# Output normalise steps moved to ScalarE, residual and output additions to VectorE

**Profile.** The page is one execution under the profiler, slowest core; times in us unless marked ns, Lnnn a source line. Parts: engine busy times, 40 slices in busy tenths (PEclk is TensorE's granted clock), DMA queues, the critical chain, the costliest instruction groups (busy, mean ns, idle before and its releaser), DMA issues. The chain is left out here.

```text
span 1318.8 us, 20450 instructions
## 1 busy us (share of the span) xinstructions
PE 1189.7 (90%) x7888; PEld 373.0 (28%) x7888; DVE 672.4 (51%) x1256; ACT 1123.4 (85%) x1340; POOL 138.9 (11%) x154
## 2 busy tenths in 40 slices
PE   0885999999999999999999999999999999986794
PEld 0442222222222222222222222222222222254563
DVE  5575344464445444543344446556545533016987
ACT  2473899999999999999989999999999999957572
POOL 3232010001000100000000000000200000120113
PEclk9997899999999999999999999999999999998898
DMA  5133011111111111101100001100100000000003
GB/s 185 37 86 86 25 33 32 33 32 34 32 32 32 34 32 32 32 27 29 32 24 19 22 24 28 32 28 28 29 27 25 25 24 2 1 0 0 1 21 107
DMA packets 32669, 45.03 MB, mean 34 GB/s; under 512 B 5122, under 2 KB 24698, under 8 KB 32572
## 3 DMA queue, kind: packets, MB, share of 16 engines
q1 hardware_dynamic: 32275, 43.46, 11.1%
q10 hardware_dynamic: 296, 0.27, 0.1%
HBM read 31.00 MB, written 12.58 MB: 33 GB/s over the span
## 5 line engine op out<-in xcount | busy, mean ns | idle before, releaser
L604 ACT ACTIVATE work<-ps 128x1024 f32<-128x1024 f32 x1024 | 973.9, 1023 | 63.9 <-PE ps L1449 60.2
L1462 PE MATMUL ps<-work,v_head 128*32 128x512 f32 x4096 | 546.4, 605 | 0.4 <-ACT work L604 0.4
L1449 PE MATMUL ps<-q_three,k_three 64*128 64x512 f16 x2048 | 395.7, 387 | 30.7 <-ACT work L604 18.1
L895 DVE TENSOR_REDUCE group_max<-ps 128x2 f32<-128x1024 f32 x256 | 312.9, 1224 | 194.4 <-PE ps L1321 194.4
L1449 PEld LDWEIGHTS ps<-q_three,k_three 64*128 64x128 f16 x2048 | 98.1, 93 | 601.1 <-ACT work L604 487.4
L1462 PEld LDWEIGHTS ps<-work,v_head 128*32 128x32 f32 x4096 | 80.6, 108 | 129.3 <-issue 116.0
L1321 PE MATMUL ps<-group_sums,q_three 48*128 48x512 f16 x512 | 99.4, 386 | 9.4 <-DVE group_sums L890 5.8
L1112 DVE COPY oT<-ps 128x512 f32<-128x512 f32 x32 | 22.1, 689 | 132.0 <-PE ps L1462 130.2
L377 POOL TENSOR_TENSOR v_head<-v_sb,one_col 128x256 f32<-128x256 f32 x32 | 19.6, 613 | 547.4 <-PE ps L1462 547.4
L1261 PE MATMUL ps<-ident_sb,token 128*128 128x128 f32 x104 | 15.5, 298 | 50.7 <-DVE token L816 38.5
L902 DVE TENSOR_SCALAR shift_row<-ps 16x128 f16<-16x128 f32 x32 | 8.9, 279 | 73.4 <-PE ps L1328 73.4
(11 more groups left out here) (183 smaller groups left out, 852.3 us busy)
## 6 DMA issues: line engine op xcount, KB each, us to landing
k_three<-k_parts SPq DMA_DIRECT2D x62, 128.0 KB
q_three<-q_parts SPq DMA_DIRECT2D x62, 128.0 KB
x_sb<-in_x SPq DMA_DIRECT2D x8, 512.0 KB, 8.5
out<-y_sb SPq DMA_DIRECT2D x8, 512.0 KB, 2.9
k_three<-k_parts SPq DMA_DIRECT2D x62, 64.0 KB
q_parts<-parts SPq DMA_DIRECT2D x16, 240.0 KB, 4.9
k_parts<-parts SPq DMA_DIRECT2D x16, 240.0 KB, 6.0
k_three<-k_parts SPq DMA_DIRECT2D x62, 60.0 KB
```

The lines of the kernel that those rows point to most:

```text
L604: nc.scalar.activation(probs[:, (g * KB + kb) % PROBS, :].rearrange("p (f a q) -> p f a q", f=2, a=2)[:, :, half, :], ps[:, half * 2:half ...
L895: nc.vector.tensor_reduce(group_max[:, g % 2, :, pair], ps[:, bank:bank + 2, :], AX_X, ALU.max).then_inc(s_gmax, 1)
L1449: last = nc.tensor.matmul(ps[:, half * 2 + n, :], kT[g % 3][rows, kb * P:(kb + 1) * P], qT[g % 3][rows, half * CT:(half + 1) * CT], start= ...
L1462: last = nc.tensor.matmul(ps[c * VW:(c + 1) * VW, 6 + g % 2, :], v_head[:, g % 2, kb, :], probs[:, (g * KB + kb) % PROBS, c * CT:(c + 1) * ...
```

**Starting point.**

| what | value |
|---|---|
| time, median of 3 | 1319.48 us (1318.28 to 1323.26) |
| the profiled execution | 1320.62 us, its span 1318.8 us |
| TensorE / VectorE / ScalarE / GpSimd busy | 90% / 51% / 85% / 11% |
| GpSimd output additions (L440), 128x1024 | 7, mean 2454 ns |
| VectorE output addition (L1193), 128x1024 | 1, 1.22 us |
| VectorE normalise of y_sb (L1036), 128x256 | 32, mean 660 ns |
| VectorE normalise of token (L1036), 128x256 | 16, mean 407 ns |

**Reference program.**

```python
def _layernorm(x, axis=-1, eps=1e-05):
    m = jnp.mean(x, axis=axis, keepdims=True)
    v = jnp.var(x, axis=axis, keepdims=True)
    return (x - m) / jnp.sqrt(v + eps)
...
x_prev = jnp.concatenate([jnp.zeros((B, 1, C), x.dtype), x[:, :-1, :]], axis=1)
xr = mu_r * x + (1.0 - mu_r) * x_prev
xk = mu_k * x + (1.0 - mu_k) * x_prev
r = jax.nn.sigmoid(jnp.einsum('btc,dc->btd', xr, W_r))
k = jnp.einsum('btc,dc->btd', xk, W_k)
k_act = jnp.square(jax.nn.relu(k))
out = r * jnp.einsum('btc,dc->btd', k_act, W_v)
...
x = L0_attn_x
x = x + _layernorm(_L0_attn_ref(_layernorm(x, axis=-1), ...), axis=-1)
x = x + _layernorm(_L0_ffn_ref(_layernorm(x, axis=-1), ...), axis=-1)
```

**Change tried.** The attention residual of chunks 4 and 5 goes from GpSimd to VectorE, behind `gated(1)`. The 8 output normalise steps go from VectorE to ScalarE, as one activation per block with `scale = rstd` and `bias = -mean * rstd`; VectorE works out the bias in one small instruction. All 8 output additions stand on VectorE. The SyncE queue waits on one semaphore for the stores.

```diff
             for c in range(BC + 2, CHUNKS):
                 pool.wait_ge(e_tr, c - 1)
                 gather(c).then_inc(e_token, 1)
-            for c in range(BC, BC + X1_POOL):
-                residual(c)
-
-
-            for c in range(OUT_POOL):
-                pool.wait_ge(f_norm, c + 1)
-                nc.gpsimd.tensor_tensor(blocks(y_sb, c * CB, CB), blocks(y_sb, c * CB, CB),
-                                        blocks(x_sb, c * CB, CB), ALU.add).then_inc(f_out_pool, 1)
-
 
         @block.scalar
         def _(act):
...
                 after(act, f_o, c - 1)
                 nc.scalar.activation(vT[:, c % 2, :, :], ps[:, 0:2, :], ACT.Sigmoid).then_inc(f_sig, 1)
 
+            def finish(c):
+
+                act.wait_ge(f_scale, c + 1)
+                for j in range(CB):
+                    blk = c * CB + j
+                    last = nc.scalar.activation(y_sb[:, blk, :], y_sb[:, blk, :], ACT.Identity,
+                                                scale=sc["rstd"][:, blk:blk + 1], bias=sc["less"][:, blk:blk + 1])
+                last.then_inc(f_norm, 1)
+
             act.wait_ge(s_omu, 1)
             act.wait_ge(s_pv, HEADS * KB)
             to_xT(0)
...
                     token_norm(3, 2 * CB)
                 if c == 4:
                     to_xT(5)
+                if c == BC + 1:
+                    for n in (0, 1, 2):
+                        finish(n)
                 if c == BC + 2:
                     token_norm(2, 2 * CB)
+                    for n in (3, 4, 5):
+                        finish(n)
                 if c == BC + 3:
                     token_norm(CHUNKS - 2, CB)
+                    finish(CHUNKS - 2)
             token_norm(CHUNKS - 1, CB)
+            finish(CHUNKS - 1)
 
 
         @block.vector
...
 
             def x1_stats(c):
                 b, cc = c // BC, c % BC
-                if b == 0 or cc < X1_POOL:
+                if b == 0:
                     dve.wait_ge(e_x1, c + 1)
                 layer_stats(x_sb, e_bn1, c)
 
...
                 dve.wait_ge(f_o, c + 1)
                 layer_stats(y_sb, f_bn, c)
 
-            def finish(c):
-
-                normalise(lambda j: y_sb[:, c * CB + j, :], y_sb, c).then_inc(f_norm, 1)
-                if c < OUT_POOL:
-                    return
+            def out_scale(first, n):
+
+                wait_answer()
+                cols = slice(first * CB, (first + n) * CB)
+                link(nc.vector.reciprocal(sc["rstd"][:, cols], sc["sd"][:, cols]))
+                nc.vector.scalar_tensor_tensor(sc["less"][:, cols], sc["mean"][:, cols], -1.0, sc["rstd"][:, cols],
+                                               ALU.mult, ALU.mult).then_inc(f_scale, n)
+
+            def add_out(c):
+
                 dve.wait_ge(f_norm, c + 1)
                 nc.vector.tensor_tensor(blocks(y_sb, c * CB, CB), blocks(y_sb, c * CB, CB),
                                         blocks(x_sb, c * CB, CB), ALU.add).then_inc(f_out, 1)
...
             attention_norm(6)
             attention_norm(7)
             gated(1)
+            add_x(4)
+            add_x(5)
             x1_stats(4)
             x1_stats(5)
             ask_sd(2, e_bn1, 6, 2 * CB)
...
             gated(4)
             mix(6)
             ask_sd(0, f_bn, BC)
-            take_rstd(0)
-            for c in (0, 1, 2):
-                finish(c)
+            out_scale(0, BC)
             mix(7)
             gated(5)
             ask_sd(2, f_bn, 6, 2 * CB)
-            finish(3)
+            for c in (0, 1, 2):
+                add_out(c)
             gated(6)
-            take_rstd(2, 2 * CB)
+            out_scale(BC, 2)
             ask_sd(6, f_bn, 7, CB)
-            finish(4)
-            finish(5)
+            add_out(3)
+            add_out(4)
             gated(7)
             ask_sd(CHUNKS - 1, f_bn, CHUNKS, CB)
-            take_rstd(CHUNKS - 2, CB)
-            finish(CHUNKS - 2)
-            take_rstd(CHUNKS - 1, CB)
-            finish(CHUNKS - 1)
+            out_scale(CHUNKS - 2, 1)
+            add_out(5)
+            out_scale(CHUNKS - 1, 1)
+            add_out(CHUNKS - 2)
+            add_out(CHUNKS - 1)
 
 
         @block.tensor
```

More of the change, by code:

```diff
@@ L50 @@
 ROOT_STEPS = 3
-X1_POOL = 2
-OUT_POOL = 7
 SERVED = H
@@ L133, in sandwich @@
               ("sd", "rstd", "ss", "y0", "z", "t", "u", "w", "d", "d0", "inn", "f", "a", "dn", "mean", "var", "m2", "lo",
-               "hi", "shift", "scale", "arg", "inv", "tmp")}
+               "hi", "shift", "scale", "arg", "inv", "tmp", "less")}
         ps = ctx.enter_context(nc.psum_tensor("ps", [P, 8, CT], F32))
@@ L171, in sandwich @@
         f_r, f_sig, f_kv, f_o, f_bn, f_norm = map(sem, ("f_r", "f_sig", "f_kv", "f_o", "f_bn", "f_norm"))
-        f_out_pool, f_out = map(sem, ("f_out_pool", "f_out"))
+        f_scale, f_out = map(sem, ("f_scale", "f_out"))
         s_done = sem("s_done")
@@ L320, in _ @@
             for c in range(CHUNKS):
-                if c < OUT_POOL:
-                    sp.wait_ge(f_out_pool, c + 1)
-                else:
-                    sp.wait_ge(f_out, c - OUT_POOL + 1)
+                sp.wait_ge(f_out, c + 1)
                 sp.dma_start(out_blocks[:, c * CB:(c + 1) * CB, :],
```

**After the run.**

| kernel | median | range |
|---|---|---|
| before | 1319.48 us | 1318.28 to 1323.26 |
| with the change | 1331.94 us | 1326.44 to 1332.29 |

A forecast was written before the change was run, and what follows sets the result against it. The last 95 us were taken as one chain through VectorE, ScalarE and TensorE, no engine full, bound by order; -1.5 + 6.3 = 4.8 us, less 0.3 for smaller items, gave 1324 us, range 1319 to 1328.5.

The forecast's parts named there:

- First step: Attention residual of chunks 4 and 5: VectorE frees about 4.1 us, pays two additions of 1.22 us, chain keeps 1.5 us gained.
- Second step: ScalarE's twelve normalise steps ahead of chunk 7's copies: 0.38 us each, 4.6 together, k of chunk 7 starting where it did.
- Third step: Normalise of chunks 4 and 5 ahead of chunk 7's relu and square: value product 5.5 us later, 6.3 us net loss.
- Fourth step: Kernel end: last normalise shrinks from 3.42 us to 1.5, last root waits behind chunk 6's normalise; together about nothing.
- smaller items: Deduction of 0.3 us from the summed loss, for items the prediction did not name.
- The strongest way against the forecast: Way to no loss: TensorE keeps its rate and the first gain reaches 3 us undiminished by two additions, giving 1320 us.

**Why the prediction was wrong.**

The forecast was 1324 us with a range of 1319 to 1328.5, with no change beyond 0.5% as the likeliest case; measured were 1331.94 us, a ratio of 1.0075 (1.0058 to 1.0092).

**The main cause, outright.** The change put the output normalise steps into ScalarE's order ahead of work that TensorE waits for. The costliest are those of chunks 4 and 5: ScalarE waits 6.31 us for their scale and works 4.04 us on them, with relu and square of chunk 7 behind them, so the last value product began 5.75 us after TensorE had run out of work. With those eight steps moved behind the last gate, and with them only the addition of chunk 4, which needs their result, the work being unchanged, the ratio to the kernel before fell from 1.0075 to 0.9999 (0.9983 to 1.0015). Moving the additions to VectorE is not the cause: with the normalise steps back on VectorE and every addition there the kernel took 1316.92 us against 1322.79 before, ratio 0.9957.

**First step, the attention residual: the gain was right, its survival was not.** The forecast was 4.1 us freed on VectorE, 2.4 paid for two additions, 1.5 us kept (these two terms give 1.7). The traces show 4.1 (the eight normalise steps went from 4.70 us to 2.67, the mix behind them from 4.81 to 2.73), 2.47 and 1.6. But "which the chain carries on" failed: TensorE had gone idle for 4.25 us instead of 1.56, and the eight transposes of chunk 4, on the chain, took 1.97 us at a granted clock of 0.50 instead of 1.09 at 1.00. Only 0.7 us was left. The 4.1 us come from GpSimd's idleness. At the end of the kernel before, four normalise steps on VectorE took 3.42 us beside this GpSimd addition of 2.34 us, and the four of another chunk, just ahead of it, 1.38 us:

```profile
1309.28 1.38 DVE L1036 TENSOR_SCALAR y_sb<-y_sb,sc_mean,sc_rstd 128x256 f32<-128x256 f32 x4
...
1310.73 2.34 POOL L440 TENSOR_TENSOR y_sb<-y_sb,x_sb 128x1024 f32<-128x1024 f32 x1 [2.54 <-DVE y_sb L1036]
```

The Trainium skill (SBUF — State Buffer, Who interferes with whom) says that of a VectorE instruction in a mode with two ports and a GpSimd instruction the one that issues first holds the shared ports for its whole length, and the other is blocked. The trace agrees: 2.04 us were lost beside an addition of 2.34.

**Second step, the twelve steps of chunks 0 to 2: this is the step that failed.** The forecast had 0.38 us each, 4.6 us, and hence a k product of chunk 7 that starts where it did and costs nothing more. The twelve took 5.99 us, 0.50 each; the product started 1.6 us later, as counted from the mix of chunk 6, behind an idle 3.93 us instead of 2.37, and took 6.74 us instead of 5.40, at a granted clock of 0.54 (1291.9 to 1298.7 us) instead of 0.68 (1288.7 to 1294.1). So a term entered as nothing was 2.9 us. The estimate had taken a step of 512 columns (0.64 us) down to 0.38 for 256, which leaves 0.12 us for all that does not grow with the columns. In the trace that part is larger: the step of 512 columns, with a scale per row, has a mean of 710 ns, and the new one of 256 columns, with a scale and a bias per row, 588 ns. The Trainium skill (ScalarE: Activation LUTs, What ACT_TABLE_LOAD costs) gives 186 ns + 0.833 ns per column, 93 ns more for each operand per row, and an overlap of 93 ns; for 256 columns and two such operands that makes an estimate of 585 ns, 0.49 us from start to start. The trace agrees, with its 588 ns and 5.99 us for twelve.

With only these twelve steps moved behind the gate of chunk 6, the stage (from the start of chunk 2's token step to the end of the last addition) took 117.5 us instead of 123.8, so a step that looked free against the old, GpSimd-slowed chain in fact held the chain back by some 6 us against what the freed VectorE made possible.

**Third step, the eight steps of chunks 4 and 5: right in mechanism and nearly in size.** Forecast: last value product 5.5 us later, 2 us more at TensorE's lower rate, less 1.2 us of slack ahead of gated(7) on VectorE, 6.3. Measured between the two traces: 5.9 us more between the start of chunk 6's value product and that of chunk 7's, 5.59 us for the latter instead of 3.62, less 1.2 of slack, 6.7 in all. The eight steps took 4.04 us instead of the 3.0 that 0.38 us each would make.

**Fourth step, the end: right in sum.** Forecast was that the last normalise gets shorter (3.42 us to 1.5), that the last root waits behind chunk 6's normalise, and that the two cancel. Between gated(7) and the last addition the distance is 8.61 us after and 8.54 before. The last normalise took 2.07 us on ScalarE, and the root did start right behind chunk 6's, at 1322.76 us.

**The sum.** Forecast -1.5 + 0 + 6.3 - 0.3 = 4.5. Measured on the same scale: -0.7 + 2.9 + 6.7 + 0.1 = 9.0, and the ratio gives 9.9 with an interval of 7.7 to 12.1. The 0.3 us for smaller items rested on no row. Of the 4.5 us missed, about 2.2 are TensorE's rate (0.9 at the transposes, 1.3 at the k product), 1.6 the later start of the k product, 0.4 the third step and 0.3 the rebate. The 1.3 at the k product is in part chance: with the same order up to there and the same idle 3.93 us the product took 5.30 us in another trace, no more than before the change. Two of the seven runs with the change, at 1326.44 us, lie inside the forecast's range; no trace shows where they gained. The strongest way against the forecast that was named, a rate that stays high, went the other way round.

**What to carry to other kernels.**

Price a move between engines by place before amount: an instruction whose input comes late holds back every later one on an in-order engine, and here eight steps of 0.5 us in the wrong place cost 6.7 of the 9.0 us that the stage grew. Ahead of the move, list what stands behind each inserted step and who waits for it; with these eight and the twelve of chunks 0 to 2 put behind the gates, the ratio to the kernel before was 0.9987 (0.9974 to 1.0001). Ask also what half of a change does alone: taking the additions off GpSimd, with the normalise left on VectorE, was a gain of 0.43%, so even the best order tried with the normalise on ScalarE (stage 112.7 us) stayed behind leaving it where it was (109.8).

**What the runs showed of the hardware.**

The same idle time does not give the same rate. Ahead of chunk 7's k product TensorE was idle 3.93 us in two kernels with the same order up to there, and the eight matmuls took 6.74 us in one trace and 5.30 in the other. The windows views of 13 us around it, first with the change (1286 to 1299), then with chunks 4 and 5 moved (1286.5 to 1299.5); the number behind the busy times is the granted clock:

```profile
1286.00:1299.00 13.00, 9.07 (x21) 4.59 (x20) 8.37 (x18) 10.81 (x19) 0.00 (x0) 0.74 0.02 7
```

```profile
1286.50:1299.50 13.00, 9.07 (x27) 5.42 (x26) 8.32 (x18) 10.86 (x20) 0.00 (x0) 0.87 0.02 5
```

Likewise chunk 3's k product took 3.70 us behind an idle 1.93 us in one kernel and 5.40 behind 1.94 us in the four others in which GpSimd is idle there. The eight take 3.60 us at a granted clock of 1.00; the group of 6.74 us has 0.54 and that of 5.30 us 0.69, so the long ones are mixtures of matmuls at the two levels, 1.2 and 2.4 GHz. The Trainium skill (TensorE: Matmul & The Clock Gate, What's actually happening) says that the clock is judged against a timer that runs independently of the kernel, so that where it changes varies from run to run; these pairs agree with that.

The time varies by 4 to 6 us between runs with nothing changed: 17 of the 31 runs of the kernel before lie between 1322.70 and 1323.78 us, 14 between 1317.91 and 1321.26, and with the change five of seven lie near 1332 and two at 1326.44. The traces show a part of it ahead of the stage: VectorE's first copy of a head's output starts between 167.8 and 170.8 us in the six traces. The granted clock from 60 to 110 us does not account for it: it is 0.97 in the kernel before, with the copy at 168.9, and also 0.97 with only the steps of chunks 4 and 5 moved, with the copy at 170.7; it is 0.93 with the change, with the copy at 170.3. What sets the group that a run falls into stays open.

```profile
60.00:110.00 50.00, 45.13 (x189) 25.71 (x188) 33.47 (x87) 36.03 (x95) 19.48 (x19) 0.97 0.28 77
```

```profile
60.00:110.00 50.00, 45.12 (x189) 25.78 (x188) 33.53 (x88) 36.02 (x95) 19.61 (x19) 0.97 0.28 76
```
